# A graph layer on one core: normalisation moved to the scalar engine, roots in pairs, bias and router waits moved

## The diff under test

The normalised tile `xn` is made by ScalarE as x * root + (-mean * root), with the small product `nm` from VectorE for two tiles at once; GpSimd takes the roots of two tiles at once and makes `vals` in one instruction instead of two. The bias is added to `x_sb` by GpSimd during the block sums instead of in the first stage. `AHEAD` falls from 4 to 1, and several lags and orders within a step change. `x` is loaded in two parts, the first six tiles ahead of it. The router's weights are loaded at the start, and TensorE and VectorE wait for them (and for GpSimd's constants, `p_k`) later: TensorE between the first and the second block, VectorE after the one-hots of the first.

```diff
 WL = 8
-AHEAD = 4
+AHEAD = 1
+EARLY = 6
 G = NS // 2
...
         static(step)
+
+
+def of_pair(work):
+
+    def both(s, par):
+        if par:
+            work(s)
+
+    return both
...
                 sp.dma_start(w_raw[:, k], w.rearrange("(c p) o -> p c o", p=128)).then_inc(s_wr, 16)
+            for a, b in HALVES:
+                sp.dma_start(x_sb[a:b, 0:EARLY, 0:D], x_v[a:b, 0:EARLY]).then_inc(s_in0, 16)
+            sp.dma_start(bias_sb[:], bias3.rearrange("a d -> () a d").to_broadcast([128, 3, D])).then_inc(s_w, 16)
             for t, w in ((wq_sb, wq), (wp_sb, wproj)):
                 sp.dma_start(t[:], w.rearrange("(c p) o -> p c o", p=128)).then_inc(s_w, 16)
-            sp.dma_start(bias_sb[:], bias3.rearrange("a d -> () a d").to_broadcast([128, 3, D])).then_inc(s_w, 16)
             for a, b in HALVES:
-                sp.dma_start(x_sb[a:b, :, 0:D], x_v[a:b]).then_inc(s_in, 16)
+                sp.dma_start(x_sb[a:b, EARLY:NS, 0:D], x_v[a:b, EARLY:NS]).then_inc(s_in, 16)
+            sp.dma_start(rw_sb[:], rw.rearrange("(c p) o -> p c o", p=128)).then_inc(s_rt, 16)
+            sp.dma_start(rb_sb[:], rb.rearrange("n -> () n").to_broadcast([128, NE])).then_inc(s_rt, 16)
...
             sp.wait_ge(v_at, G)
-            sp.dma_start(rw_sb[:], rw.rearrange("(c p) o -> p c o", p=128)).then_inc(s_rt, 16)
-            sp.dma_start(rb_sb[:], rb.rearrange("n -> () n").to_broadcast([128, NE])).then_inc(s_rt, 16)
             fast = sp.value_load(fits[0:1, 0:1], min_val=0, max_val=1)
...
-            def root1(s, par):
+            def root1(s):
...
                 gp.sem_inc(alone_gp, 1)
-                gp.tensor_scalar(ve[:, par:par + 1], mv[:, par, 1:2], EPS, None, ALU.add).then_inc(p_ve, 1)
+                gp.tensor_scalar(ve[:], mv[:, :, 1:2].rearrange("p t a -> p (t a)"), EPS, None, ALU.add).then_inc(p_ve, 2)
                 gp.wait_ge(p_ve, s + 1)
-                wait(gp, v_xn, s - 1)
-                gp.tensor_tensor(rs[:, par:par + 1], ve[:, par:par + 1], mhalf[0:NB], ALU.pow).then_inc(v_rs, 1)
-
-            def add_bias(s, par):
-
-                gp.wait_ge(v_xn, s + 1)
-                gp.tensor_tensor(x_sb[:, s, 0:D], x_sb[:, s, 0:D], bias[0:NB], ALU.add).then_inc(p_b, 1)
+                wait(gp, a_xn, s - 1)
+                gp.tensor_tensor(rs[:], ve[:], mhalf[0:NB].to_broadcast([NB, 2]), ALU.pow).then_inc(v_rs, 2)
...
                 gp.wait_ge(a_y, s + 1)
-                gp.wait_ge(p_b, s + 1)
+                gp.wait_ge(a_xn, s + 1)
                 gp.tensor_tensor(x_sb[:, s, 0:D], x_sb[:, s, 0:D], yz[:, par, D:2 * D], ALU.add).then_inc(v_base, 1)
...
                 wait(gp, pe_rt, g - 1)
-                for k, t in enumerate((vd, vs)):
-                    col = t[:, bass.ds(g * GC, GC)].rearrange("p (a c) -> p a c", a=1).to_broadcast([128, NI, GC])
-                    gp.tensor_tensor(vals[par][:, k], ohI[par].rearrange("p (i c) -> p i c", c=GC), col, ALU.mult).then_inc(p_val, 1)
+                over_k = [128, 2, NI, GC]
+                col = vds[:, :, bass.ds(g * GC, GC)].rearrange("p k (a c) -> p k a c", a=1).to_broadcast(over_k)
+                own = ohI[par].rearrange("p (k i c) -> p k i c", k=1, c=GC).to_broadcast(over_k)
+                gp.tensor_tensor(vals[par], own, col, ALU.mult).then_inc(p_val, 1)
...
             gp.wait_ge(v_bias, 1)
-            gp.tensor_tensor(bias, biast, bias_sb[:, 2], ALU.add).then_inc(v_bias, 1)
+            gp.tensor_tensor(bias[:], biast, bias_sb[:, 2], ALU.add).then_inc(v_bias, 1)
             gp.wait_ge(v_bias, 2)
-            run_mixed(gp, [(0, NG, values), (AHEAD, NS, root1), (AHEAD + 1, NS, add_bias), (AHEAD + 3, NS, add_root)], AHEAD + 6)
+            run_mixed(gp, [(AHEAD, NS, of_pair(root1)), (0, NG, values), (AHEAD + 4, NS, add_root)], AHEAD + 7)
             for k in range(2):
...
                 run(gp, G, [(0, q_add), (4, add_attention)], peel=6)
+            def add_bias(g):
+
+                pair = x_sb[:, g * 2:g * 2 + 2, 0:D]
+                gp.tensor_tensor(pair, pair, bias[0:NB].rearrange("p (a d) -> p a d", a=1).to_broadcast([NB, 2, D]), ALU.add).then_inc(p_b, 1)
+
             gp.wait_ge(v_at, G)
...
                     gp.tensor_tensor(y_lo[:, g, :], y_raw[:, g, :], y_hi[:, g, 0:D].bitcast(F32), ALU.subtract).then_inc(p_lo, 1)
+                for g in range(2):
+                    add_bias(g)
             with gp.If(fast == 0):
+                for g in range(G):
+                    add_bias(g)
                 gp.memset(src2[:], -1).then_inc(s_c, 1)
...
                 root(g)
+                if g + 2 < G:
+                    with gp.If(fast == 1):
+                        add_bias(g + 2)
                 if g:
...
                          ps[:, 7, 0:2 * NI].rearrange("p (k i) -> p k i", k=2)).then_inc(a_rv, 1)
+
+            def norm(s):
+
+                act.wait_ge(v_nm, s + 1)
+                wait(act, pe_tr, s - 1)
+                for t in range(2):
+                    act.activation(xn[:, t], x_sb[:, s - 1 + t, 0:D], ACT.Identity, bias=nm[:, t:t + 1], scale=rs[:, t:t + 1]).then_inc(a_xn, 1)
...
             act.wait_ge(s_id, 4)
-            run_mixed(act, [(2, NG, store_slots), (AHEAD + 1, NS, xt_high), (AHEAD + 2, NS, kv_act)], AHEAD + 6)
+            run_mixed(act, [(AHEAD + 1, NS, of_pair(norm)), (2, NG, store_slots), (AHEAD + 3, NS, kv_act), (AHEAD + 2, NS, xt_high)], AHEAD + 7)
...
                 pe.wait_ge(r_ohr, g + 1)
-                pe.wait_ge(p_val, g * 2 + 2)
+                pe.wait_ge(p_val, g + 1)
                 wait(pe, a_rv, g)
...
-                pe.wait_ge(v_xn, s + 1)
+                pe.wait_ge(a_xn, s + 1)
                 wait(pe, v_xl, s)
...
             pe.wait_ge(p_wl, 2)
-            run_mixed(pe, [(2, NG, route), (AHEAD + 4, NS, context), (AHEAD + 1, NS, tr), (AHEAD + 2, NS, kvyz), (0, NG, ranks)], AHEAD + 6)
+            run_mixed(pe, [(2, NG, route), (AHEAD + 5, NS, context), (AHEAD + 3, NS, kvyz), (AHEAD + 2, NS, tr), (0, NG, ranks)], AHEAD + 7)
             pe.wait_ge(r_ready, 1)
...
-            pe.wait_ge(s_rt, 32)
-            pe.wait_ge(p_k, 7)
             fast = pe.value_load(fits[0:1, 0:1], min_val=0, max_val=1)
...
                 block_sums(0, True, False)
+                pe.wait_ge(s_rt, 32)
+                pe.wait_ge(p_k, 7)
                 block_sums(1, False, False)
...
-                wait(v, p_val, g * 2 - 2)
+                wait(v, p_val, g - 1)
                 wait(v, r_prod, g - 1)
...
                 if isinstance(s, int) and s == 0:
+                    v.wait_ge(s_in0, 32)
+                if isinstance(s, int) and s == EARLY:
                     v.wait_ge(s_in, 32)
+                v.sem_inc(alone_v, 1)
+                v.bn_stats(st[:, par], x_sb[:, s, 0:D]).then_inc(v_st, 1)
+
+            def stats2(s, par):
+
+                v.wait_ge(v_st, s + 1)
                 wait(v, v_rs, s - 1)
                 v.sem_inc(alone_v, 1)
-                v.bn_stats(st[:, par], x_sb[:, s, 0:D]).then_inc(v_st, 1)
-
-            def stats2(s, par):
-
-                v.wait_ge(v_st, s + 1)
-                wait(v, v_xn, s - 1)
-                v.sem_inc(alone_v, 1)
                 v.bn_aggr(mv[:, par], st[:, par]).then_inc(v_ag, 1)
-            def norm(s, par):
+            def less_mean(s):
                 v.wait_ge(v_rs, s + 1)
-                wait(v, pe_tr, s - 1)
-                v.tensor_scalar(xn[:, par], x_sb[:, s, 0:D], mv[:, par, 0:1], rs[:, par:par + 1], ALU.subtract, ALU.mult).then_inc(v_xn, 1)
+                wait(v, a_xn, s - 1)
+                v.scalar_tensor_tensor(nm[:], mv[:, :, 0:1].rearrange("p t a -> p (t a)"), -1.0, rs[:], ALU.mult, ALU.mult).then_inc(v_nm, 2)
...
             v.sem_inc(r_prep, 1)
-            run_mixed(v, [(AHEAD + 1, NS, norm), (1, NG, pick_rank), (0, NG, hot_block), (1, NG, sum_rank), (AHEAD, NS, stats1),
-                          (0, NG, count_own), (AHEAD + 1, NS, xt_low), (AHEAD, NS, stats2), (1, NG, hot_rank),
-                          (AHEAD + 3, NS, keys)], AHEAD + 6)
+            run_mixed(v, [(AHEAD + 1, NS, of_pair(less_mean)), (AHEAD, NS, stats1), (1, NG, pick_rank), (AHEAD, NS, stats2),
+                          (AHEAD + 3, NS, xt_low), (0, NG, hot_block), (1, NG, sum_rank), (AHEAD + 4, NS, keys), (0, NG, count_own), (1, NG, hot_rank)], AHEAD + 7)
...
                 v.wait_ge(pe_d, i * QP + QP)
+                v.wait_ge(p_b, i + 1)
                 v.tensor_scalar(cm[:], ps[0:NB, 2:4, D], 1.0, None, ALU.max).then_inc(v_cm, 1)
...
-            v.wait_ge(p_k, 7)
-            v.wait_ge(s_rt, 32)
             fast = v.value_load(fits[0:1, 0:1], min_val=0, max_val=1)
...
                     low(q)
+                v.wait_ge(p_k, 7)
+                v.wait_ge(s_rt, 32)
```

More of the change, by code:

```diff
@@ L63, in static @@
                 work(step - lag, (step - lag) % 2)
+    assert peel >= max(lag for lag, _, _ in stages) + 2
     for step in range(peel):
@@ L119, in gps_layer @@
```

(31 more changed lines are left out.)

## The computation

```python
xn = _layernorm(x)                                   # (6250, 256)
# graph part
agg = segment_sum(xn[src], dst, 6250)
mean = agg / max(cnt, 1)
gnn = xn @ W1.T + b1 + mean @ W2.T + b2
# linear attention, 8 heads of 32
q = elu(xn @ Wq.T) + 1; k = elu(K) + 1               # K, V = halves of xn @ Wkv.T
out = (q @ (k.T @ v)) / max(q . k.sum(), 1e-6)
mix = out @ Wproj.T + bproj
x = x + gnn + mix
# experts: each token goes to its argmax of 32
xf = _layernorm(x)
idx = argmax(xf @ router_w.T + router_b)
h = relu(xf @ W1e[idx] + b1e[idx])
x = x + relu(h @ W2e[idx] + b2e[idx])
```

## Baseline

| | before |
|---|---|
| median of 3 runs | 1504.55 us (1499.52 to 1504.81) |
| the profiled execution's own time | 1499.58 us |
| its span in the profile | 1497.8 us |
| TensorE matmul busy | 1343.1 us (90%) |
| TensorE weight load busy | 1193.9 us (80%) |
| VectorE busy | 1177.1 us (79%) |
| ScalarE busy | 658.9 us (44%) |
| GpSimd busy | 671.8 us (45%) |

### One profiled run, no edit

One profiled execution on the slowest core, in us unless ns is written; L12 is line 12 of the kernel. 1 busy time (PEld: TensorE's weight loads), 2 busy tenths in 40 slices (PEclk: granted clock), 3 DMA queues, 4 the chain that ended last, 5 costly groups with the idle time before them and its releaser, 6 DMA issues.

```text
span 1497.8 us, 34456 instructions
## 1 busy us (share of the span) xinstructions
PE 1343.1 (90%) x9886; PEld 1193.9 (80%) x9886; DVE 1177.1 (79%) x4174; ACT 658.9 (44%) x1382; POOL 671.8 (45%) x852
## 2 busy tenths in 40 slices
PE   0689999999899689999999999999999999994995
PEld 0467777777677578999999999999999999993774
DVE  6979999997599797788887778888778888863774
ACT  0133333334344374444444444444444444441773
POOL 4779988897498840211221121122112112112776
PEclk9989999999899989999999999999999999995998
DMA  9940000000111100000000000000000000014561
GB/s 193 251 110 21 21 21 21 21 17 24 36 56 53 48 2 1 8 7 7 7 14 7 7 7 7 7 7 14 7 7 7 7 7 7 14 46 147 181 179 41
DMA packets 61923, 61.45 MB, mean 41 GB/s; under 512 B 22569, under 2 KB 56321, under 8 KB 61692
## 3 DMA queue, kind: packets, MB, share of 16 engines
q1 hardware_dynamic: 49149, 41.20, 11.0%
q0 software_dynamic: 12736, 19.80, 4.4%
HBM read 30.97 MB, written 34.04 MB: 43 GB/s over the span
## 4 chain that ended last, share of the span: by engine, by line
PE 59%; POOL 13%; DVE 11%; issue 10%; DMA 3%; DVEq 1%; POOLq 1%; SPq 1%; ACT 0%; ACTq 0%
PE ps L864 20%; PE ps L865 20%; PE ps L854 9%; POOL vals L437 3%; PE ps L774 3%; POOL ve L415 2%; POOL y_raw L469 2%; PE ps L757 2%; POOL qf L458 2%; PE ps L989 1%; DMA y_table<-yz 1%; DVE prod L1065 1%; DVE ohs L1176 1%; POOL rs L418 1%; PE ps L998 1%
## 5 line engine op out<-in xcount | busy, mean ns | idle before, releaser
L864 PE MATMUL ps<-y_hi,cnt_T 128*126 128x258 f32 x2600 | 700.1, 302 | 7.6 <-DVE x_sb L1187 7.6
L865 PE MATMUL ps<-y_lo,cnt_T 128*126 128x256 f32 x2600 | 645.9, 281 | 0.0
L682 ACT CAST cnt_T<-ps 128x512 fp32r<-128x512 f32 x650 | 379.1, 587 | 421.3 <-PE ps L854 418.5
L864 PEld LDWEIGHTS ps<-y_hi,cnt_T 128*126 128x126 f32 x2600 | 488.7, 188 | 17.0 <-DVE x_sb L1187 10.4
L865 PEld LDWEIGHTS ps<-y_lo,cnt_T 128*126 128x126 f32 x2600 | 488.2, 188 | 0.0
L1176 DVE TENSOR_SCALAR ohs<-iota_b,cols 128x256 bf16<-128x256 bf16 x1300 | 382.2, 294 | 0.0
L1175 DVE TENSOR_SCALAR oht<-iota_b,cols 128x128 bf16<-128x128 bf16 x1300 | 333.2, 257 | 8.5 <-PE ps L854 2.6
L854 PE MATMUL ps<-ohs,oht 128*128 128x256 bf16 x1300 | 251.1, 278 | 10.2 <-DVE ohs L1176 8.6
L543 POOL TENSOR_SCALAR fve<-x_sb 125x1 f32<-125x1 f32 x50 | 13.7, 274 | 339.9 <-DVE x_sb L1202 339.9
L757 PEld LDWEIGHTS ps<-vals,ohr 128*128 128x128 bf16 x832 | 82.5, 149 | 52.0 <-issue 39.9
L757 PE MATMUL ps<-vals,ohr 128*128 128x50 bf16 x832 | 92.0, 281 | 33.2 <-DVE ohr L1079 33.2
(11 more groups left out here) (194 smaller groups left out, 2194.8 us busy)
## 6 DMA issues: line engine op xcount, KB each, us to landing
tokens_in<-nobody SPq DMA_DIRECT2D x2, 5200.0 KB, 42.6
xs<-tokens_in SPq DMA_DIRECT2D x40, 260.0 KB, 3.0
y_table<-yz SPq DMA_DIRECT2D x50, 125.0 KB
x_sb<-in_x SPq DMA_DIRECT2D x1, 5600.0 KB
y_raw<-in_w SPq DMA_DIRECT2D x1, 2088.1 KB
y_raw<-in_w SPq DMA_DIRECT2D x1, 2048.0 KB
out<-ys,xs POOLq DMA_INDIRECT x80
y_raw<-y_table,window_ix POOLq DMA_INDIRECT x52, 2.7
```

The source lines that it names most:

```text
L682: act.copy(cnt_T[par][:].rearrange("p t h n -> p (t h n)"), ps[:, par, :]).then_inc(a_cn, 1)
L864: pe.matmul(ps[0:NB + 1, 2 + h, 0:D + 2], w, y_hi[:, g, :], start=(first and t == 0), stop=False)
L865: mm = pe.matmul(ps[0:NB + 1, 2 + h, 0:D], w, y_lo[:, g, :], start=False, stop=(last and t == 1))
```

## A guess before measuring

The prediction took TensorE to become the first stage's limit and to stay the block sums' limit. From 1504.55 us it took 16 (first stage) and 3.9 (router load), added 1 (bias additions): 1486 us, range 1475 to 1498.

## On the chip

New time over old: 1.0174, so slower.

The changed kernel takes 1530.53 us (median of 4 runs, 1523.42 to 1532.38) against 1504.03 us for the kernel before (median of 4 runs): a ratio of 1.0174, 95% interval 1.0136 to 1.0212. It is slower by about 26 us; 1486 us had been forecast. The profiled execution took 1530.5 us, its span is 1528.3 us.

The account below looks back on a forecast made before the run.

Parts of the forecast that it names:

- 5.9 us for a step of the first stage: First stage: a step was to fall from 6.3 us to an estimated 5.9 us, with the rank chain between TensorE and VectorE.
- 0.73 us of normalisation off VectorE: First stage: the change was to take 0.73 us of norm from VectorE in each step.
- 0.74 us of bias and half of a 1.16 us addition off GpSimd: First stage: GpSimd was to lose 0.74 us of bias and half of a root's 1.16 us addition per step.
- TensorE as the limit: First stage: TensorE, with 5.75 us of work in each step, was to become what bounds the step.
- save 16 us: First stage after about 90 us: 294 us before against 277 us after, some 16 us saved.
- GpSimd waited for VectorE's next one-hot: First stage before the change: VectorE's norm waits 28.7 us for GpSimd's root, then GpSimd waits for VectorE's next one-hot.
- 47 steps left instead of 45: First stage after about 90 us: 45 steps at 6.3 us plus a 9 us tail before, 47 at 5.9 us after.
- The removal of the load from the path: At 521 us: moving the router's wait was to remove its 3.38 us load, with its issue about 3.9 us.
- 1 us on all 25 bias additions: Block sums: 25 bias additions on GpSimd were to cost about 1 us, the sums staying bound by TensorE.
- the strongest way to slower: Block sums: TensorE waits 1 us in each of 25 blocks; first stage gives only 5 us; about 1520 us; slower: 0.05.

Follow-up runs that it names:

- run 164: Not a follow-up run: the words count matmuls; by 90.7 us TensorE had executed 164 in the changed kernel, against 216 in the kernel before.

## Review

### Why the prediction was wrong

**The main cause.** GpSimd's two multiplications for `vals` were merged into one, and VectorE's scan, which starts while it runs, now waits until the whole instruction is over: 2.10 us instead of 1.06 us. With the multiplications apart again, and all else of the change kept, the kernel took 1490.0 us against 1530.5 us; with the merge alone in the kernel before, 1519.8 us against 1504.7 us. So the merge costs 40 us in the changed kernel, and without it the change is a gain of about 15 us. A further run kept both values in one instruction but cut it in two by blocks: 1492.5 us. It is the length of GpSimd's instruction that counts, and not its form.

**The step that failed: 5.9 us for a step of the first stage, with the merge of `vals` put at nothing.** The forecast took 0.73 us of normalisation off VectorE, and 0.74 us of bias and half of a 1.16 us addition off GpSimd, left every other duration as it was, and then saw TensorE as the limit, with 5.75 us of work to a step and 5.9 us in all. The merge was not priced at all, although it is part of the change. The changed kernel's step was 6.9 us between 250 and 350 us; with `vals` in two instructions it was 5.87 us.

**Where the forecast came near, it was partly luck.** The kernel without the merge took 1490.0 us, 4 us from the forecast of 1486 us. But TensorE was not its limit: it was busy 5.56 us of the 5.87 us (189.38 x 36 / 1227), while VectorE was busy 199.4 of 200 us, waits for GpSimd included (`ohr` took 1.91 us on average, against 1.19 us at its shortest in the kernel before). The first stage was to save 16 us, from 294 us before (45 steps at 6.3 us and a tail of 9 us, which make 292.5 us) and 277 us after. By the traces it lasted some 289 us from 90 us on in the kernel before, and ended 9.8 us earlier without the merge (369.8 us against 379.6 us).

**The sign was in the rows before.** A 125x1 addition on GpSimd (`ve`) took 1.16 us there on average; at 369.18 us of the same trace, beside no large instruction of VectorE, it took 0.22 us. And of two equal multiplications `vd` took 0.95 us and `vs` 1.64 us. Those long times were mostly waits for VectorE: `vs` ended 0.75 us after the scan and `ve` 0.08 us after `ohr`. So the half of the 1.16 us that the forecast took off GpSimd was mostly a wait and not work. (That GpSimd waited for VectorE's next one-hot, as the forecast said, is right, 11.7 us between 150 and 350 us, though the rows that it named do not show it.) The Trainium skill, SBUF — State Buffer, "Who interferes with whom", says that GpSimd and VectorE share a port pair under an exclusive lock, that a VectorE instruction with two inputs in SBUF contends with a GpSimd instruction that reads SBUF, and that issue order decides who blocks. This trace agrees for the scan: it ends 0.85 us after the merged instruction when that one began first, and where the scan began first it took 0.97 us and `vals` 2.39 us instead of 1.70 us.

**The limit.** TensorE was to become the limit. In the changed kernel no engine was: a ring of two steps took 13.63 us, from `ohr` through TensorE's projections, ScalarE's copies and VectorE's late scan back to `ohr`. How much of the 40 us comes by the order of work within the step is open: with the merge kept and the transposes and their copies put earlier, the kernel took 1517.2 us, 13 us less, and the waits stood in part at other instructions.

**TensorE's clock.** It was taken as unchanged. Waiting 1.0 us for the late one-hot in every second step, TensorE was then granted half its clock for about 3.4 us, 0.88 on average against 0.96 before. With extra matmuls in the gap the clock was 0.96 again, and the kernel took 1522.0 us: a gain of 6 to 8.5 us, hardly clear of the spread of the runs. The other 32 us down to 1490.0 us remained at the granted clock that the kernel before has too. What the clock costs by itself was not isolated, since the engines' waits shifted as well. The Trainium skill, TensorE: Matmul & The Clock Gate, "What's actually happening", says that the gate follows how busy TensorE has been. The trace fits this in so far as the half clock came in the steps with the gap. No rule of idle time follows from these runs: with the merge alone in the kernel before, a stretch with TensorE busy 42.0 of 50 us had the full clock.

**The smaller lead.** Behind the stores of the first tiles, held until 90.7 us, TensorE had run 164 matmuls instead of 216. The forecast had this (47 steps left instead of 45). At the 5.2 matmuls per us of the changed kernel (1676 between 90.7 and 411 us) the missing 52 are, as an estimate, about 10 us of the loss. A run with `AHEAD` back at 4 took 1521.0 us, but its runs spread over 15 us and other waits shifted in it, so it does not prove the estimate. The kernel without the merge has the same 164 and is still faster than before.

**The waits for the router.** The removal of the load from the path was right: from the end of the last attention sum to the sequencer's entry into the block sums it took 4.1 us before (520.28 to 524.37 us) and nothing in the changed kernel. The chain of the changed kernel goes from the last attention sum straight to the block sums:

```profile
548.76 1.26 POOL x_sb L478
550.05 0.55 DVEq L1299
...
587.29 1.20 DVE oht L1210
588.49 1.25 DVE ohs L1211
594.56 0.89 DVE x_sb L1223 x2
```

Most of what was gained there was given back at once. From the sequencer's entry to the first mean it takes 594.56 - 550.05 = 44.5 us; before it was 565.70 - 524.37 = 41.3 us. In the changed kernel GpSimd adds the first two biases just then, 2.49 us from 587.17 us, and two one-hots of 0.24 and 0.28 us take 1.28 and 1.33 us. The forecast put 1 us on all 25 bias additions; these two alone cost about 2 us of the 3.2 us, and the rest of the 3.2 us stays open. From the first mean to the end it is 933.7 us against 932.1 us, so the other 23 cost some 1.6 us at most, if nothing else moved there: the strongest way to slower, 1 us in each block, did not happen.

### What to carry to other kernels

Where two engines take turns by whole instructions, the length of each instruction is a cost to the other engine: merging two instructions shortens their owner's busy time (2.59 to 1.71 us here, most of it a wait handed over) and can cost the neighbour more (1.06 to 2.10 us). Before merging, look in the timeline at what the other engine starts in that window and whether it lies on the ring that sets the step. Durations of the same form that differ (0.95 and 1.64 us, 0.22 and 1.16 us) mark waits hidden in busy time; they move when the order moves.

### What was not expected of the hardware

- A VectorE scan of 128x400 took 0.97 us where it began before GpSimd's instruction, and 2.1 us when GpSimd's instruction of 1.7 us had begun 0.5 us earlier; a 128x128 one-hot went from 0.24 to 1.28 us beside a bias addition of 125x512 on GpSimd.
- Twelve projections took 4.4 us instead of 2.9 us in the steps in which TensorE had stood idle for 1.0 us; extra matmuls in that gap raised the stage's granted clock from 0.88 to 0.96.
- Two splits of the same product, by value (1490.0 us) and by block (1492.5 us), gave nearly the same, so the operands' form did not matter.
